# Attention in float32r parts on one core: value matmuls in plain float32 on two column tiles, denominators summed on GpSimd, q and k stacked by engines, units unrolled

## The edit

The probabilities are kept as plain float32 only. The value matmul is plain float32: queries 0 to 511 give rows 0 to 63 of the sum and queries 512 to 1023 rows 64 to 127, so that its two matmuls stand on two column tiles of 64 columns. GpSimd adds the probability tiles of a unit, and a matmul with ones turns the sum into denominators spread over the same rows. VectorE takes the reciprocal of 128x512 elements, multiplies by the gates, and weighs and splits the output directly into its place. ScalarE and VectorE write the high and low parts of q and k straight into the stacks, which have three sets; one DMA copy of q is left. The maxima are found by halves of 512 keys, three or four halves to a tile of scores. The output projection uses three products (high high, low high, high low) on two row tiles. The loop over heads is unrolled. Most of the lines taken out stand in the listing above and are left out of the diff.

```diff
+    NPB = 5
...
+    MAXES = (0, 3, 3, 4, 3, 3, 0, 0)
+    PROJECT_AT = 6
+    NS = 3
...
+            (prob, acc, gate_w, weight, o_sum) = overlay(
...
+            [("prob", [P, NPB, T], F32), ("acc", [P, 2, T], F32), ("gate_w", [P, 2, HALF], F32),
+             ("weight", [P, HALF], F32), ("o_sum", [P, HALF], F32)])
...
+        def final_bank(pair, half):
+            return ((psM[:, 0:HALF], psM[:, HALF:2 * HALF]), (bank(0), bank(1)), (bank(2), bank(3)),
+                    (psO[:, 0:HALF], psO[:, HALF:2 * HALF]))[pair][half][:, 0:C]
+        FINAL_AT = (0, 1, 2, 0, 1, 2, 0, 3)
...
+            def copy_q(z):
+                sp.wait_ge(q_hi_kept, NH * (z + 1))
+                sp.dma_start(qm[z % NS][0:DH, :].bitcast(F32), qq[z % NS][0:DH, :].bitcast(F32)).then_inc(qm_set[z % NS], 16)
...
+            def add_probs(u, t):
+                pool.wait_ge(exp_done, NT * u + t + 1)
+                if t == 1:
+                    if u >= 2:
+                        pool.wait_ge(den_done, u - 1)
+                    ins = prob[:, (NT * u) % NPB, :], prob[:, (NT * u + 1) % NPB, :]
+                else:
+                    pool.wait_ge(sum_done, summed(NT * u + t - 1))
+                    ins = acc[:, u % 2, :], prob[:, (NT * u + t) % NPB, :]
+                nc.gpsimd.tensor_tensor(acc[:, u % 2, :], *ins, ALU.add).then_inc(sum_done, 1)
...
+            def keep_hi(z, half, src=psM):
+                s, view = z % NS, slice(half * HALF, (half + 1) * HALF)
+                act.wait_ge(qk_done, NH * z + half + 1)
+                act.copy(qq[s][0:DH, view], src[0:DH, view]).then_inc(q_hi_kept, 1)
+                act.copy(kk[s][DH:P, view], src[DH:P, view]).then_inc(k_hi_kept, 1)
+                act.copy(kk[s][0:DH, view], src[DH:P, view]).then_inc(kk_kept, 1)
...
+            def exp_tile(s):
+                act.wait_ge(scores_done, s + 1)
+                if s >= NPB:
+                    act.wait_ge(pv_done, s - NPB + 1)
+                    act.wait_ge(sum_done, summed(s - NPB))
+                act.activation(prob[:, s % NPB, :], psS[:, s % 2, :], ACT.Exp, scale=SCALE).then_inc(exp_done, 1)
...
-            def keep_qk_lo(z, b, src=psM):
-                dve.wait_ge(qk_hi_kept, z + 1)
-                dve.tensor_tensor(qk_lo[b][:, :], src[:, :], qk_hi[b][:, :], ALU.subtract).then_inc(qk_lo_kept, 1)
...
+            def keep_lo(z, half, src=psM):
+                s, view = z % NS, slice(half * HALF, (half + 1) * HALF)
+                dve.wait_ge(q_hi_kept, NH * z + half + 1)
+                dve.tensor_tensor(qq[s][DH:P, view], src[0:DH, view], qq[s][0:DH, view], ALU.subtract).then_inc(q_lo_kept, 1)
+                dve.wait_ge(kk_kept, NH * z + half + 1)
+                dve.tensor_tensor(k1[s][0:DH, view], src[DH:P, view], kk[s][DH:P, view], ALU.subtract).then_inc(k_lo_kept, 1)
...
+            def find_max(v, m):
+                dve.wait_ge(max_scores, NH * NT * v + m + 1)
+                dve.reduce_max(row_max[:, m // NH, m % NH:m % NH + 1], unit_half(psM, m % NH), AX.X).then_inc(max_found, 1)
...
-            def low_part(u, t):
-                dve.wait_ge(hi_done, NT * u + t + 1)
-                if not (isinstance(u, int) and NT * u + t < 2):
-                    dve.wait_ge(pv_done, NT * u + t - 1)
-                t = t % NT
-                dve.tensor_tensor(prob_lo[:, t % 2, :], prob[:, t % 2, :], prob_hi[:, t % NPH, :], ALU.subtract).then_inc(lo_done, 1)
...
             def weigh(w):
-                dve.wait_ge(den_moved, 16 * (w + 1))
-                dve.reciprocal(rden[:, :], den[:, :]).then_inc(rden_done, 1)
+                dve.wait_ge(den_done, w + 1)
+                dve.wait_ge(gate_fetched[w % 2], 32 * (w // 2 + 1))
+                if w:
+                    dve.wait_ge(o_read, 2 * w)
+                dve.reciprocal(weight[:, :], unit_half(psO, 1 - w % 2)).then_inc(rden_done, 1)
                 dve.wait_ge(rden_done, w + 1)
-                dve.wait_ge(gate_fetched, 16 * (w + 1))
-                if not (isinstance(w, int) and w == 0):
-                    dve.wait_ge(weight_stored, 16 * w)
-                dve.tensor_tensor(weight[:, :], rden[:, :], gate[:, :], ALU.mult).then_inc(weight_done, 1)
+                dve.tensor_tensor(weight[:, :], gate_w[:, w % 2, :], weight[:, :], ALU.mult).then_inc(weight_done, 1)
...
+            def finish(w):
+                h, b = divmod(w, B)
+                dve.wait_ge(weight_done, w + 1)
+                if w == 0:
+                    dve.wait_ge(base_stored, 16)
+                else:
+                    dve.wait_ge(o_done, w)
+                dve.tensor_tensor(o_sum[:, :], unit_half(psO, w % 2), weight[:, :], ALU.mult).then_inc(o_read, 1)
+                dve.tensor_tensor(o_hi[:, b, h, :], unit_half(psO, w % 2), weight[:, :], ALU.mult).then_inc(o_read, 1)
+                dve.wait_ge(o_read, 2 * (w + 1))
+                dve.tensor_tensor(o_lo[:, b, h, :], o_sum[:, :], o_hi[:, b, h, :], ALU.subtract).then_inc(o_done, 1)
...
+            for u in range(U):
+                m = 0
+                for t in range(NT):
+                    if t == 2 and u:
+                        weigh(u - 1)
+                    if u + 1 < U:
+                        for m in range(sum(MAXES[:t]), sum(MAXES[:t + 1])):
+                            find_max(u + 1, m)
+                    if t == PROJECT_AT - 1 and u + 1 < U:
+                        split_max(u + 1)
+                    if t == PROJECT_AT - 1 and u:
+                        finish(u - 1)
+                    if t >= PROJECT_AT and u + 2 < U:
+                        keep_lo(u + 2, t - PROJECT_AT)
+                    if u == U - 1 and t < 4:
...
+            def max_half(v, m):
+                s, (t, half) = v % NS, divmod(m, NH)
+                if m == 0:
+                    pe.wait_ge(kk_kept, NH * (v + 1))
+                    pe.wait_ge(q_lo_kept, NH * (v + 1))
+                    pe.wait_ge(k_lo_kept, NH * (v + 1))
+                if m >= 2:
+                    pe.wait_ge(max_found, NH * NT * v + m - 1)
+                pe.matmul(unit_half(psM, half), qq[s][:, t * P:(t + 1) * P], unit_half(kk[s], half),
+                          start=True, stop=True).then_inc(max_scores, 1)
...
+            def score(u, t):
+                n, s = NT * u + t, u % NS
+                if n >= 2:
+                    pe.wait_ge(exp_done, n - 1)
+                keys = slice(t * P, (t + 1) * P)
                 for half in range(NH):
+                    pe.matmul(unit_half(psS[:, n % 2, :], half), kk[s][:, keys], unit_half(qq[s], half), start=True, stop=False)
                 if t == 0:
+                    pe.wait_ge(ones_set if s < 2 else ones2_set, 2 if s < 2 else 1)
+                    pe.wait_ge(qm_set[s], 16 * (u // NS + 1))
                     pe.wait_ge(max_set, 16 * (u + 1))
                 for half in range(NH):
+                    mm = pe.matmul(unit_half(psS[:, n % 2, :], half), k1[s][0:DH + 2, keys], unit_half(qm[s][0:DH + 2, :], half),
+                                   start=False, stop=True)
                 mm.then_inc(scores_done, 1)
...
+            def pv_tile(u, t):
                 if t == 0:
+                    pe.wait_ge(v_fetched[u % NS], 16 * (u // NS + 1))
+                    if u == 0:
                         pe.wait_ge(base_done, NT)
                     else:
-                with_ones, v_lo = v_st[b][:, t, 0:DH + 2], v_st[b][:, t, VLO:VLO + DH]
+                        pe.wait_ge(rden_done, u)
+                    if u >= 2:
+                        pe.wait_ge(o_read, 2 * (u - 1))
+                pe.wait_ge(exp_done, NT * u + t + 1)
                 for half in range(NH):
-                    mm = pe.matmul(psO[0:DH + 2, half * HALF:(half + 1) * HALF], with_ones,
-                                   hi[:, half * HALF:(half + 1) * HALF], start=(t == 0), stop=False)
-                    if t == NT - 1 - LAG and half == 0:
+                    mm = pe.matmul(unit_half(psO, u % 2)[half * DH:(half + 1) * DH, :], v_raw[u % NS][:, t, :],
+                                   unit_half(prob[:, (NT * u + t) % NPB, :], half), start=(t == 0), stop=(t == NT - 1))
+                mm.then_inc(pv_done, 1)
...
+            def denominators(u):
+                pe.wait_ge(sum_done, (NT - 1) * (u + 1))
+                if u == 0:
+                    pe.wait_ge(base_done, NT)
+                else:
+                    pe.wait_ge(o_read, 2 * u)
                 for half in range(NH):
+                    mm = pe.matmul(unit_half(psO, 1 - u % 2)[half * DH:(half + 1) * DH, :], ones64[:, :],
+                                   unit_half(acc[:, u % 2, :], half), start=True, stop=True)
+                mm.then_inc(den_done, 1)
...
+            def project_out(k, heads):
+                b, t = divmod(k, NT // 2)
                 for h in heads:
...
+                    for n, (o, w) in enumerate(((o_hi, wo_hi), (o_lo, wo_hi), (o_hi, wo_lo))):
+                        for half in range(NH):
```

(130 more changed lines are left out.)

430 lines of the change are left out of this document (131 added, 299 removed).

## What the kernel has to compute

```python
def _L0_ffn_ref(x, Wq, Wkv, Ws, Wo, bo):
    s = jax.nn.sigmoid(x @ Ws)
    vals, idx = jax.lax.top_k(s, TOPK)
    scores = jnp.zeros_like(s).at[bi, ti, idx].set(vals)
    q = (x @ Wq).reshape(b, t, H, DH).transpose(0, 2, 1, 3)
    kv = (x @ Wkv).reshape(b, t, 2, H, DH).transpose(2, 0, 3, 1, 4)
    k, v = (kv[0], kv[1])
    attn = jax.nn.softmax(jnp.einsum('bhid,bhjd->bhij', q * scale, k), axis=-1)
    out = jnp.einsum('bhij,bhjd->bhid', attn, v)
    proj = jnp.einsum('bhtd,hde->bhte', out, Wo) + bo[None, :, None, :]
    return jnp.einsum('bhte,bth->bte', proj, scores)
x = x + _L0_xattn_ref(_layernorm(x, axis=-1), ctx_1024, ctx_1024, ...)
x = x + _L0_ffn_ref(_layernorm(x, axis=-1), ...)
```

## Where the time went without the edit

| | before |
|---|---|
| time, median of 3 | 617.41 us (615.12 to 620.05) |
| span of the profiled execution | 612.1 us, 7368 instructions |
| TensorE matmul busy | 537.6 us, 88%, x2363 |
| TensorE weight load busy | 368.3 us, 60% |
| VectorE busy | 445.1 us, 73% |
| ScalarE busy | 340.9 us, 56% |
| GpSimd busy | 260.5 us, 43% |
| chain that ended last | PE 49%, DVE 25%, issue 10%, DMA 7%, ACT 6% |
| low part of the probabilities, VectorE, 128x1024 | x112, 185.1 us, 1652 ns each |
| the same on GpSimd | x16, 38.5 us, 2407 ns each |
| row maximum, VectorE, 128x1024 | x128, 156.0 us, 1218 ns each |
| exponential, ScalarE, 128x1024 | x128, 131.4 us, 1027 ns each |

### Profiler output for the unedited kernel

How to read it: one execution, slowest core, us unless ns; L and a number is a source line. 1 busy time by engine, 2 the same in 40 slices (tenths; PEclk the granted TensorE clock), 3 DMA queues, 4 the chain that set the end, 5 groups by cost and what they waited for, 6 DMA issues and landing times.

```text
span 612.1 us, 7368 instructions
## 1 busy us (share of the span) xinstructions
PE 537.6 (88%) x2363; PEld 368.3 (60%) x2363; DVE 445.1 (73%) x487; ACT 340.9 (56%) x384; POOL 260.5 (43%) x177
## 2 busy tenths in 40 slices
PE   3995998799898989898989899988989897979897
PEld 3684775566565656465656555555656564647597
DVE  4867475767787878787878787878787787793442
ACT  2537531658484747475757565665657484746600
POOL 1512122333546544645455464627372727170800
PEclk9997999899999999999999999999999999888999
DMA  7000465741616060606152524334342525710315
GB/s 243 10 0 2 118 178 143 254 95 46 154 28 156 18 164 18 155 23 158 35 138 56 125 68 104 89 92 99 74 103 71 127 65 130 181 35 2 103 42 166
DMA packets 31290, 59.17 MB, mean 97 GB/s; under 512 B 11619, under 2 KB 18310, under 8 KB 30854
## 3 DMA queue, kind: packets, MB, share of 16 engines
q1 hardware_dynamic: 27718, 46.85, 29.2%
q0 software_dynamic: 3552, 12.06, 8.5%
HBM read 16.49 MB, written 8.65 MB: 41 GB/s over the span
## 4 chain that ended last, share of the span: by engine, by line
PE 49%; DVE 25%; issue 10%; DMA 7%; ACT 6%; POOL 1%; SPq 1%; DVEq 0%; ACTq 0%; POOLq 0%
DVE prob_lo L894 9%; DVE row_max L823 7%; PE psM L1086 6%; PE psO L1205 6%; PE psM L1078 6%; PE psS L1188 6%; PE psO L1211 6%; PE psS L1179 5%; PE psO L1216 5%; DVE max_parts L831 2%; ACT prob_hi L718 2%; ACT prob L714 2%; DVE xn L759 2%; PE psS L1225 1%; PE psM L1049 1%
## 5 line engine op out<-in xcount | busy, mean ns | idle before, releaser
L894 DVE TENSOR_TENSOR prob_lo<-prob,prob_hi 128x1024 fp32r<-128x1024 f32 x112 | 185.1, 1652 | 14.6 <-ACT prob_hi L718 14.4
L823 DVE TENSOR_REDUCE row_max<-psM 128x1 f32<-128x1024 f32 x128 | 156.0, 1218 | 53.6 <-PE psM L1086 53.3
L714 ACT ACTIVATE prob<-psS 128x1024 f32<-128x1024 f32 x128 | 131.4, 1027 | 69.5 <-PE psS L1188 64.9
L718 ACT CAST prob_hi<-prob 128x1024 fp32r<-128x1024 f32 x128 | 134.4, 1050 | 6.3
L1205 PE MATMUL psO<-prob_hi,v_st 128*66 128x512 f32 x256 | 83.0, 406 | 27.4 <-DVE prob_lo L894 25.6
L531 POOL TENSOR_TENSOR prob_lo<-prob,prob_hi 128x1024 fp32r<-128x1024 f32 x16 | 38.5, 2407 | 125.9 <-ACT prob_hi L718 125.9
L1086 PE MATMUL psM<-kk,qq 128*128 128x512 f32 x256 | 85.9, 417 | 6.8 <-DVE row_max L823 4.2
L1188 PE MATMUL psS<-qm,k 128*128 128x512 f32 x256 | 81.3, 399 | 2.4 <-DMA qm<-neg_max 2.4
L1216 PE MATMUL psO<-prob_lo,v_st 128*66 128x512 f32 x256 | 81.1, 398 | 0.0
L1179 PE MATMUL psS<-qq,kk 128*128 128x512 f32 x256 | 80.5, 396 | 0.4 <-issue 0.4
L1211 PE MATMUL psO<-prob_hi,v_st 128*64 128x512 f32 x256 | 80.7, 397 | 0.0
(11 more groups left out here) (183 smaller groups left out, 675.5 us busy)
## 6 DMA issues: line engine op xcount, KB each, us to landing
kk<-qk_hi SPq DMA_DIRECT2D x32, 256.0 KB, 3.6
qq<-qk_hi SPq DMA_DIRECT2D x16, 256.0 KB, 4.5
qq<-qk_lo SPq DMA_DIRECT2D x16, 256.0 KB, 4.8
k<-qk_lo SPq DMA_DIRECT2D x16, 256.0 KB, 3.3
qm<-qk_hi SPq DMA_DIRECT2D x16, 256.0 KB, 3.9
v_d<-xnT POOLq DMA_DIRECT2D x8, 512.0 KB, 3.9
v_raw<-v_d SPq DMA_DIRECT2D x16, 256.0 KB, 3.6
wide<-weight_d SPq DMA_DIRECT2D x15, 256.0 KB, 3.4
```

The lines of the kernel that those rows point to most:

```text
L714: act.activation(prob[:, t % 2, :], psS[:, t % 2, :], ACT.Exp, scale=SCALE).then_inc(exp_done, 1)
L718: act.copy(prob_hi[:, t % NPH, :], prob[:, t % 2, :]).then_inc(hi_done, 1)
L823: dve.reduce_max(row_max[:, b, t:t + 1], psM[:, :], AX.X).then_inc(max_found, 1)
L894: dve.tensor_tensor(prob_lo[:, t % 2, :], prob[:, t % 2, :], prob_hi[:, t % NPH, :], ALU.subtract).then_inc(lo_done, 1)
```

## A guess before measuring

TensorE was taken as the fullest engine, not saturated. Its work, group waits and stand (26.3 + 3.3 + 3.9 = 33.5 us, say 31.5) gave +2.6 us over 15 units, +39, less 5 at the end: 650 us, range 592 to 705.

## On the chip

The edit cost 14.1% of the run time.

The changed kernel took 705.81 us (median of four, 700.65 to 708.73) against 618.73 us of the kernel before beside it; the ratio is 1.141, with a 95% interval of 1.133 to 1.149. The profiled execution has a span of 704.6 us, 92.5 us more than before.

A forecast was written before the change was run, and what follows sets the result against it.

The forecast's parts named there:

- About 3.4 us for the reciprocal: VectorE's reciprocal of the denominators, widened to 512 columns a row, takes about 3.4 us, by 237 ns at 16 and 955 at 128.
- The forecast stand of 3.9 us: In each unit TensorE waits near 3.9 us for VectorE's reciprocal, the product and a reduction behind it.
- Less what the estimate doubles, say 31.5: Terms of a unit sum to 33.5 us; double counting is taken off, leaving about 31.5 us, +2.6 us over 15 units.
- 26.3 of TensorE's work: TensorE's own work in a unit barely shrinks and, with 1.4 us added for denominators, comes to about 26.3 us.
- 3.3 of waits in the groups of maxima: Maxima sharing two banks stall TensorE about 0.7 us in three groups and 1.2 us in the fourth of a unit.
- The value tile: Four float32 value instructions of a key tile overlap only once between column tiles: three slots of 0.45 us, 1.37 us, as before.
- The denominators: TensorE's work for the denominators adds 1.4 us to a unit.
- If they don't overlap at all, it is near 700 us: Slower case: the two column tiles of the value matmuls do not overlap, and the kernel takes near 700 us.
- The unit of the kernel before: A unit before the change takes about 28.9 us, from its 109 matmuls and 106 in a stretch of 28.00 us.
- The other side: Column tiles overlap fully: value tiles 0.91 us, a unit about 28 us, kernel 598 us; faster by over 1% had chance 0.27.
- The ends: Behind the last score, five short transfers fewer but three projection products instead of two: about -5 us.

## Review

### Why the prediction was wrong

The forecast was 650 us, with a range of 592 to 705 us, from a unit that grows by 2.6 us. The direction and the place (waits of TensorE for VectorE, above all behind the wide reciprocal) were right, the size was not: the kernel took 705.8 us, and the mean unit grew by 5.4 us, from 30.06 to 35.46 us.

**The main cause.** VectorE's reciprocal of the denominators grew from 64x16 to 128x512 elements and takes 3.36 us; it and the product behind it stand ahead of the maxima in VectorE's order, and TensorE, whose order has a third half maximum there, stands 4.21 us in the third key tile of 14 of the 16 units. Behind the stand its clock is at the lower level. With a plain copy in the place of the reciprocal, and everything else as changed, the kernel took 615.3 us, against 620.2 us of the kernel before: that one instruction and what follows from it is worth the whole loss, and the gains and costs of the rest of the change come out even. In the mean unit it was worth 5.71 us: 2.67 us of the reciprocal's own length, 0.89 us of the product (1.58 to 0.69 us), and about 2 us that are left for the clock, as much as filling the stand gave (1.98 us).

**"About 3.4 us for the reciprocal" was right.** It came from two narrow ones in the kernel before, 237 ns at 16 and 955 ns at 128 elements to a row, and measured 3356 ns at 512. The stand was forecast at 3.9 us and is 4.21 us of idle time. The product behind the reciprocal was put at the time of its neighbours; it takes 1.58 us beside GpSimd's additions. With those cut short the product took 0.69 us, the stand 3.2 us and the kernel 690.6 us.

**No term for the clock: the first step that failed.** The sum held the stand and not what comes behind it. In the first 4 us behind it the granted clock was 0.50 to 0.59, and a value tile (the four value instructions of a key tile) took 1.91 instead of 1.01 us. With 14 matmuls that nothing reads in each stand, the clock stayed at 1.00 and the kernel took 670.9 instead of 705.8 us. The mean unit fell by 1.98 us, so about 30 us of the 87 us lost are the clock's; the other 5 us of that gain lie outside the 15 distances from which it is read, 3 us of them ahead of the first unit. The 30 us alone were enough to leave the range. In the units of the kernel before, most waits for VectorE were short (1.3 us ahead of the value matmuls, with the clock at 1.00 behind them), but near its end the trace has a row for this cost, a wait of 2.77 us for a maximum and the 4 us behind it:

```profile
545.79 1.22 PE L1086 MATMUL psM<-kk,qq 128*128 128x512 f32 x2 [2.77 <-DVE row_max L823]
```

```profile
core 0: us, PE busy (x) PEld busy (x) DVE busy (x) ACT busy (x) POOL busy (x), PEclk, DMA share, GB/s
545.80:549.80 4.00, 3.92 (x9) 2.02 (x10) 3.96 (x4) 0.00 (x0) 1.57 (x2) 0.50 0.30 66
```

The granted clock is 0.50 there, and pairs of matmuls took 0.85 instead of 0.45 us. The forecast stand of 3.9 us was longer than this wait, so a term for the clock could have been priced from it. The Trainium skill ("TensorE: Matmul & The Clock Gate", Part 1, what's actually happening) says that the clock gate is set by how busy TensorE has been of late and has two states; the filled stand agrees.

**"Less what the estimate doubles, say 31.5": the second step that failed.** The terms came to 33.5 us (26.3 of TensorE's work, 3.3 of waits in the groups of maxima, 3.9 of the stand), and 2 us were taken off as counted twice, without a row behind it. Nothing of the kind is seen: the groups of maxima (three or four in a row on TensorE, which share two banks and so wait for VectorE's reductions) cost 0.9 us in three tiles and 1.3 us in a fourth, about 4.0 us in a unit where 3.3 were forecast, beside the stand of the third tile. With the third and fourth maxima of each tile put behind the value matmuls the kernel took 643.9 us; with the copy as well, 564.0 us and 26.6 us a unit. Alone the two edits gave 61.9 and 90.5 us, together 141.8 us: they add up but for 1.05 us a unit, of which 0.95 us is a new wait for the split of the maxima.

**The value tile: mis-sized the other way.** The forecast was three slots of 0.45 us, 1.37 us, on the ground that the instructions start in order and only the last of one column tile could meet the first of the other. Measured were 1.01 us: the four instructions start two by two, so both column tiles are at work all the time. With both matmuls on one column tile the four took 1.86 us and the kernel 790.9 us. The denominators took 0.9 to 1.0 us, not 1.4. Over a unit these two terms were about 3.3 us too large.

**The rest of TensorE's work: too small.** Of the 26.3 us, 13.9 us were left for scores, maxima and projections. With the copy and the moved maxima together, a unit of 26.3 us, less its wait of 0.95 us, eight value tiles and the denominators of 1.01 us each, leaves 16.3 us for them, 2.3 us more. The two errors in TensorE's work thus cancel for the most part, by luck. With the measured sizes the terms are 25.3 (TensorE's work), 4.0 (groups), 4.2 (stand) and 2.0 us (clock), 35.5 us in all, and the mean unit measured 35.46 us. (This sum is an estimate: the groups and TensorE's work share a few tenths of a microsecond, and not every unit has a stand.)

**"If they don't overlap at all, it is near 700 us"** gives the measured time, but not its reason: the column tiles overlap in full.

**The unit of the kernel before** was taken as 28.9 us from 109 matmuls to a unit and 106 counted in a 28 us stretch (the division gives 28.8); the distances of the maxima give 30.06 us.

**The other side**, 598 us if the column tiles overlap fully, had its condition met and still did not come: it needed the waits on VectorE to cost no more than forecast. With the copy in the place of the reciprocal and the maxima moved, the kernel is indeed 57 us faster than the one before (564.0 against 621.2 us), though its weights are not inverted and its output is not the reference's.

**The ends.** The stretch behind the last exponential was forecast 5 us shorter and is 6.7 us shorter (38.8 to 32.1 us). The stretch ahead of the first was put at no change and is 11.6 us longer. The first scores start 6 us later, and their second half then waits 4.8 us for the transfer of the maxima, which is issued at 115.78, right behind those of the values, though the maxima were copied at 108.9. What delays the first scores was not tried; several us of that stretch vary from run to run. The last unit has a wait of its own that the forecast lacks: TensorE stands 8.44 us (649.70 to 658.14) ahead of its first value tile, because VectorE waits for the weights of the output projection and splits them, and takes the reciprocal only then.

### What to carry to other kernels

When a change widens an instruction of an engine with slack, ask what stands behind it in that engine's order and who waits for that: here VectorE was only 62% busy, and one instruction of 3.36 us ahead of a reduction cost 5.7 us a unit. Reductions put ahead of the reciprocal in VectorE's order, or a reciprocal in pieces between them, would be the next thing to try; neither was run. Price a stand of TensorE of some microseconds with the clock that follows it, by rows of slow and fast instructions of the same shape, and look for such rows in the whole trace and not in its steady part alone. Add waits that lie in different tiles in full. A term such as "minus overlap" needs a row too.

### What the runs showed of the hardware

- Plain float32 matmuls on two column tiles of 64 columns run in pairs: four instructions of 512 columns in 1.01 us, 1.86 us on one column tile. The float32r matmuls on two row tiles (64 rows each) of the output projection run two at a time as well:

```profile
673.48 3.06 PE psM L1110 x48
```

  This line is from the changed kernel's chain of work that ended last: 48 matmuls of 256 columns in 3.06 us, 0.064 us each, where the full array's took 0.120 us each before (64 in 7.69 us).
- Each of the 14 stands of 4.2 us was followed by about 4 us mostly at the lower clock (granted clock 0.50 to 0.59), and filling them with matmuls that nothing reads took 30 us off the units (705.8 to 670.9 us for the kernel). Stands of 3.2 us (with GpSimd's additions cut short) were followed by 0.70 to 0.71 over 4 us, and one of 2.77 us in the kernel before by 0.50; waits of about 1.3 us there left it at 1.00.
- VectorE's product of two operands in SBUF takes 0.69 us alone and 1.58 us beside GpSimd's additions; the subtraction of the output's two parts takes 0.69 us with the additions cut short and 2.61 us beside whole ones. The reductions and products that read PSUM stay at 0.69 us in both cases.
